# The scan's masks as whole operations, Relu with a bias column on ScalarE, and a reordered first stage

**Profile.** One profiled execution on the slowest core, in us unless ns is written; L12 is line 12 of the kernel. 1 busy time (PEld: TensorE's weight loads), 2 busy tenths in 40 slices (PEclk: granted clock), 3 DMA queues, 4 the chain that ended last, 5 costly groups with the idle time before them and its releaser, 6 DMA issues. The chain is left out here.

```text
span 2915.3 us, 50718 instructions
## 1 busy us (share of the span) xinstructions
PE 2774.8 (95%) x16392; PEld 2219.8 (76%) x16392; DVE 1948.6 (67%) x3402; ACT 1772.4 (61%) x3144; POOL 1306.6 (45%) x1227
## 2 busy tenths in 40 slices
PE   4799999999999999999999978999999999999997
PEld 3677777777777777777777766888888788787875
DVE  6567778778677677677786755666565565555665
ACT  3687787787877877877877733444443444434433
POOL 2367577576676676675766643212120211112003
PEclk7899999999999999999999979999999999999998
DMA  3222222232221212222222111101010100101001
GB/s 123 103 80 73 76 90 73 75 102 71 73 84 61 90 67 83 86 79 74 86 71 70 59 41 44 44 21 46 15 51 15 44 27 31 36 22 44 15 15 47
DMA packets 65703, 175.12 MB, mean 60 GB/s; under 512 B 15552, under 2 KB 22080, under 8 KB 65472
## 3 DMA queue, kind: packets, MB, share of 16 engines
q1 hardware_dynamic: 65472, 172.32, 17.4%
HBM read 166.65 MB, written 5.31 MB: 59 GB/s over the span
## 5 line engine op out<-in xcount | busy, mean ns | idle before, releaser
L1594 ACT ACTIVATE probs<-a_s,nmax 128x128 f32<-128x128 f32 (+3 forms) x256 | 135.5, 529 | 462.9 <-DVE nmax L1634 456.9
L840 POOL TENSOR_TENSOR M<-srow,cf 128x512 f32<-128x512 f32 x256 | 298.2, 1186 | 88.0 <-DMA srow<-scratch_s_row 83.2
L751 DVE SCALAR_TENSOR_TENSOR hs<-pj,cw,hs 128x511 f32<-128x511 f32 (+2 forms) x384 | 286.2, 745 | 22.6 <-ACT hs L683 13.5
L832 POOL TENSOR_TENSOR yb<-hst,cf 128x512 f32<-128x512 f32 x128 | 154.9, 1210 | 269.8 <-ACT hst L716 246.1
L787 DVE TENSOR_TENSOR M<-M,cbm 128x512 f32<-128x512 f32 x256 | 257.6, 1016 | 10.0 <-issue 6.8
L73 PE MATMUL ob<-wo_h,gh 128*128 128x512 f32 x512 | 251.8, 492 | 7.3 <-DVE gl L808 4.3
L1469 POOL TENSOR_TENSOR awo_l<-araw,awo_h 128x1024 fp32r<-128x1024 f32 x16 | 39.9, 2493 | 462.0 <-ACT awo_h L1465 462.0
L73 PE MATMUL pj<-xh,whs_h 128*128 128x512 f32 x512 | 212.8, 416 | 22.6 <-POOL whs_l L825 8.5
L777 DVE TENSOR_TENSOR xdt<-tb,cf 128x512 f32<-128x512 f32 x128 | 88.4, 691 | 203.1 <-issue 144.7
L1640 DVE TENSOR_TENSOR pT_l<-a_t,pT_h 128x128 fp32r<-128x128 f32 (+3 forms) x256 | 124.4, 486 | 130.2 <-ACT pT_h L1601 130.2
L75 PE MATMUL ob<-wo_h,gl 128*128 128x512 f32 x512 | 202.9, 396 | 0.0
(11 more groups left out here) (270 smaller groups left out, 8293.5 us busy)
## 6 DMA issues: line engine op xcount, KB each, us to landing
srow<-scratch_s_row SPq DMA_DIRECT2D x128, 512.0 KB, 4.8
raw<-in_scan_pieces SPq DMA_DIRECT2D x96, 512.0 KB, 3.3
araw<-in_attention_pieces SPq DMA_DIRECT2D x64, 512.0 KB, 3.2
raw<-in_bc_pieces SPq DMA_DIRECT2D x16, 256.0 KB, 2.6
scratch_coef<-coef SPq DMA_DIRECT2D x1, 2624.0 KB, 11.1
cf<-scratch_coef SPq DMA_DIRECT2D x14, 164.0 KB, 4.3
x_raw<-in_xT SPq DMA_DIRECT2D x2, 1024.0 KB, 6.5
acc<-in_x SPq DMA_DIRECT2D x1, 2048.0 KB, 16.1
```

Source lines behind the costliest of these rows:

```text
L751: dve.scalar_tensor_tensor(out[:, shift:], bank[:, 0:SEQ - shift], w[:, 3 - shift:4 - shift], out[:, shift:], ALU.mult, ALU.add).then_inc( ...
L832: pool.tensor_tensor(yb[i % 4][:, :, :], hst[i % 2][:, :, :], coef(half, SKIP, 0), ALU.mult).then_inc(skip_ready, 1)
L840: pool.tensor_tensor(M[n % 4][:, :, :], srow[i % 2][:, 4 * a:4 * a + 4, :], cf[half][:, at:at + 4].unsqueeze(2).broadcast_to([P, 4, P]), A ...
L1594: act.activation(probs[i % NZ][:, :], sb_[i % 2][:, 0:width], ACT.Exp, bias=nmax[:, i:i + 1], accum_out=rsum[:, i:i + 1]).then_inc(s_read[ ...
```

**Old kernel.**

| | us |
|---|---|
| median of three runs | 2921.1 |
| profiled execution | 2917.0 |
| its span in the trace | 2915.3 |
| TensorE (PE) busy | 2774.8 (95%) |
| VectorE (DVE) busy | 1948.6 (67%) |
| ScalarE (ACT) busy | 1772.4 (61%) |
| GpSimd (POOL) busy | 1306.6 (45%) |
| granted TensorE clock, mean | 0.979 |

**Computes.**

```python
# x: (2, 512, 512); H, P, N, G, K, CHUNK = 128, 64, 128, 8, 4, 128
proj = einsum('bsd,ed->bse', x, in_proj_w)            # gate | hs,B,C | dt
hBC = silu(causal depthwise conv(proj[hs,B,C], conv_w) + conv_b)
hs, Bm, Cm = split(hBC);  A = -exp(A_log)
dt = clip(softplus(proj[dt] + dt_bias), 0, 100)
A_cum = cumsum(dt * A within the chunk)
L = exp(segsum(dt * A))                               # L[l, s] = exp(A_cum[l] - A_cum[s]) for l >= s, else 0
Y_diag = einsum('bzlhn,bzshn,bhzls,bzshp->bzlhp', Cc, Bc, L, hs * dt)
states = einsum('bzlhn,bhzl,bzlhp->bzhpn', Bc, exp(A_cum[-1] - A_cum), hs * dt)
Y = Y_diag + Y_off(previous states) + hs * D
g = Y * silu(gate); out = grouped_rms_norm(g) * norm_w @ out_proj_w.T
```

**Change tried.** The two half masks of 4 heads become one of 8. GpSimd's subtraction is gone: ScalarE takes Relu of the row with the negated sum as a bias column, one instruction for each head (8 of 128x128), and one Exp over 128x1024; VectorE multiplies once. `SUM` is stored with its sign changed. `M` and `srow` are allocated before the first stage, and four of its tensors lie in `x_raw`. In the first stage the rows of steps 0 and 1 are loaded, and Relu and Exp of step 0 done; four projections instead of two stand ahead of the sums, the taps of two of them ahead of the rest of dt on VectorE; GpSimd splits pieces 4 and 5 only after `am`.

```diff
...
 EARLY_PROJECTIONS = [("tile", 0), ("bc", 0), ("tile", 1), ("bc", 1), ("tile", 2), ("tile", 3)]
-BEFORE_SUMS = 2
+BEFORE_DECAY, BEFORE_SUMS = 2, 4
+DECAYS = ("decay",)
+RELUS = ("relu",)
 
...
     A = S.sb("A", [P, H])
-    pre, mag, u, um1, is1, lnu, dt, am = (S.sb(name, [P, NT, H]) for name in ("pre", "mag", "u", "um1", "is1", "lnu", "dt", "am"))
+    pre, mag, u, um1 = (x_raw[:, k, :].rearrange("p (t h) -> p t h", h=H) for k in range(KD))
+    is1, lnu, dt, am = (S.sb(name, [P, NT, H]) for name in ("is1", "lnu", "dt", "am"))
     dtT, e, Ssum, expo, decay, rest = mag, mag, um1, u, is1, lnu
...
             step(dve.reciprocal(dt[:, :, :], um1[:, :, :]))
+            for what, i in EARLY_PROJECTIONS[:BEFORE_DECAY]:
+                stages(0, what, i)
             dve.wait_ge(act_done, LN_MADE)
...
             step(dve.tensor_scalar(am[:, :, :], am[:, :, :], CLAMP, None, ALU.min), "am")
-            for what, i in EARLY_PROJECTIONS[:BEFORE_SUMS]:
+            for what, i in EARLY_PROJECTIONS[BEFORE_DECAY:BEFORE_SUMS]:
                 stages(0, what, i)
...
                 sp.dma_start(cf[i][:, :], coef[:, i, :]).then_inc(cf_full[i], 16)
+            sp.wait_ge(rows_stored, 16)
+            for n in range(2):
+                stages(0, "rows", n)
             sp.dma_start(D["coef"].rearrange("g p n -> p g n"), coef[:, :, :]).then_inc(coef_stored, 16)
...
                                base=0, pattern=[[1, P]], channel_multiplier=-1).then_inc(made, 1)
-            for n in range(EARLY_PIECES):
+            for n in range(4):
+                stages(0, "split", n)
+            pool.wait_ge(vstep, done_at["am"])
+            for n in range(4, EARLY_PIECES):
                 stages(0, "split", n)
...
             pool.tensor_copy(coef[:, :, SKIP * NT * HH:(SKIP * NT + 1) * HH], rows[:, 2, :].rearrange("p (g j) -> p g j", j=HH)).then_inc(coef_ready, 1)
-            pool.wait_ge(vstep, done_at["dt"])
             pool.tensor_copy(slots(DT), grouped(dt)).then_inc(coef_ready, 1)
             pool.wait_ge(act_done, SUM_COPIED)
-            pool.tensor_copy(slots(SUM), grouped(Ssum)).then_inc(coef_ready, 1)
+            pool.tensor_scalar(slots(SUM), grouped(Ssum), -1.0, None, ALU.mult).then_inc(coef_ready, 1)
 
...
                                tots[i][:, :].rearrange("p (t g j) -> p g t j", g=2 * NG, j=HH), ACT.Exp, scale=-1.0).then_inc(coef_ready, 1)
-            for what, i in EARLY_PROJECTIONS[BEFORE_SUMS:]:
+            stages(0, *EARLY_PROJECTIONS[BEFORE_SUMS])
+            for what in RELUS:
+                stages(0, what, 0)
+            for what in DECAYS:
+                stages(0, what, 0)
+            for what, i in EARLY_PROJECTIONS[BEFORE_SUMS + 1:]:
                 stages(0, what, i)
...
            ("state", 0), ("project", -1), ("gate0", 1), ("gate", 1), ("turn", 0), ("hturn", 1)]
-ACT_SLOT = [("project", -2), ("split0", 0), ("split1", 0), ("turn", -1), ("gate", 0), ("hturn", 0), ("relu0", 1), ("relu1", 1),
-            ("tile", 0), ("bturn", 0), ("decay0", 1), ("bc", 0), ("square", -1), ("decay1", 1), ("silu", 0), ("bcsilu", 0)]
-DVE_SLOT = [("decay1", 0), ("split0", 0), ("hturn", 0), ("xdec", 0), ("project", -2), ("split1", 0), ("turn", -1), ("off", 0),
-            ("diag", 0), ("tile", 0), ("bc", 0), ("cb", 0), ("decay0", 1), ("state", 0)]
-POOL_SLOT = [("gate", -1), ("rms", -2), ("decay0", 1), ("decay1", 1), ("split0", 0), ("hturn", 0), ("carry", 0), ("split1", 0),
+ACT_SLOT = [("project", -2), ("split0", 0), ("split1", 0), ("turn", -1), ("gate", 0), ("hturn", 0), ("relu", 1),
+            ("tile", 0), ("bturn", 0), ("bc", 0), ("square", -1), ("decay", 1), ("silu", 0), ("bcsilu", 0)]
+DVE_SLOT = [("decay", 0), ("split0", 0), ("hturn", 0), ("xdec", 0), ("project", -2), ("split1", 0), ("turn", -1), ("off", 0),
+            ("diag", 0), ("tile", 0), ("bc", 0), ("cb", 0), ("state", 0)]
+POOL_SLOT = [("gate", -1), ("rms", -2), ("split0", 0), ("hturn", 0), ("carry", 0), ("split1", 0),
              ("off", 0)]
...
         BT, CTr = S.sb("BT", [P, NB, SEQ]), S.sb("CT", [P, NB, SEQ])
+        M = [S.sb(f"M{i}", [P, HH, P]) for i in range(2)]
+        srow = [S.sb(f"srow{i}", [P, HH, P]) for i in range(2)]
         pj = [S.ps(f"pj{i}") for i in range(2)]
...
 
-        def is_early(what, i):
+        def is_early(order, what, i):
+            if what in DECAYS + RELUS:
+                return order is not DVE_ORDER and i == 0
+            if what == "rows":
+                return i < 2
             if what in ("load", "split"):
...
                 if i >= 0:
-                    if not is_early(what, i):
+                    if not is_early(order, what, i):
                         stages(0, what, i)
...
                 elif what == "rows":
-                    after(sp, diff_ready, g, 2 * STEPS, 2 * (i - 2) + 1)
+                    after(sp, e_relu, g, STEPS, i - 2)
                     first = (2 * g + half_of(i)) * HH * P
...
                     after(pe, xdt_ready, g, STEPS, i)
-                    for a in range(2):
-                        after(pe, m_ready, g, 2 * STEPS, 2 * i + a)
-                        for j in range(4):
-                            h = 4 * a + j
-                            for rows in (slice(0, HP), slice(HP, P)):
-                                done = pe.matmul(yd[rows, h * HP:(h + 1) * HP], M[(2 * i + a) % 4][:, j, rows], xdt[i % 2][:, h, :],
-                                                 start=True, stop=True)
+                    after(pe, m_ready, g, STEPS, i)
+                    for h in range(HH):
+                        for rows in (slice(0, HP), slice(HP, P)):
+                            done = pe.matmul(yd[rows, h * HP:(h + 1) * HP], M[i % 2][:, h, rows], xdt[i % 2][:, h, :],
+                                             start=True, stop=True)
                     done.then_inc(yd_ready, 1)
...
                     act.activation(flat(hst[i % 2][:, :, :]), tb[:, :], ACT.Copy).then_inc(hst_ready, 1)
-                elif what in ("relu0", "relu1"):
-                    n = 2 * i + int(what[-1])
-                    after(act, diff_ready, g, 2 * STEPS, n)
-                    act.activation(flat(M[n % 4][:, :, :]), flat(M[n % 4][:, :, :]), ACT.Relu).then_inc(e_relu, 1)
-                elif what in ("decay0", "decay1"):
-                    n = 2 * i + int(what[-1])
-                    after(act, e_relu, g, 2 * STEPS, n)
-                    act.activation(flat(M[n % 4][:, :, :]), flat(M[n % 4][:, :, :]), ACT.Exp, scale=-1.0).then_inc(e_ready, 1)
+                elif what == "relu":
+                    half = half_of(i)
+                    after(act, row_full[i % 2], g, STEPS // 2, i // 2, 16)
+                    after(act, cf_full[half], g, 1, 0, 16)
+                    after(act, yd_ready, g, STEPS, i - 2)
+                    at = (SUM * NT + tile_of(i)) * HH
+                    for j in range(HH):
+                        done = act.activation(M[i % 2][:, j, :], srow[i % 2][:, j, :], ACT.Relu, bias=cf[half][:, at + j:at + j + 1])
+                    done.then_inc(e_relu, 1)
+                elif what == "decay":
+                    after(act, e_relu, g, STEPS, i)
+                    act.activation(flat(M[i % 2][:, :, :]), flat(M[i % 2][:, :, :]), ACT.Exp, scale=-1.0).then_inc(e_ready, 1)
                 elif what == "turn":
...
                     after(dve, cb_ready, g, NB, i)
-                    after(dve, m_ready, g, 2 * STEPS, 2 * (i + 3) * NZ - 1 - 2 * STEPS)
+                    after(dve, m_ready, g, STEPS, (i + 3) * NZ - 1 - STEPS)
                     dve.tensor_tensor(cbm[:, i, :, :], tb[:, :].rearrange("p (z l) -> p z l", l=P),
...
                     dve.tensor_tensor(xdec[:, :, :], heads(tb[:, :]), coef(half_of(i), DT_DECAY, tile_of(i)), ALU.mult).then_inc(xdec_ready, 1)
-                elif what in ("decay0", "decay1"):
-                    n = 2 * i + int(what[-1])
+                elif what == "decay":
                     b = (i // NZ) % 2
-                    after(dve, e_ready, g, 2 * STEPS, n)
+                    after(dve, e_ready, g, STEPS, i)
                     after(dve, cb_read, g, NB, b)
-                    dve.tensor_tensor(M[n % 4][:, :, :], M[n % 4][:, :, :], cbm[:, b, i % NZ, :].unsqueeze(1).broadcast_to([P, 4, P]),
+                    dve.tensor_tensor(M[i % 2][:, :, :], M[i % 2][:, :, :], cbm[:, b, i % NZ, :].unsqueeze(1).broadcast_to([P, HH, P]),
                                       ALU.mult).then_inc(m_ready, 1)
...
                     pool.tensor_tensor(yb[i % 4][:, :, :], hst[i % 2][:, :, :], coef(half, SKIP, 0), ALU.mult).then_inc(skip_ready, 1)
-                elif what in ("decay0", "decay1"):
-                    a = int(what[-1])
-                    n, half = 2 * i + a, half_of(i)
-                    after(pool, row_full[i % 2], g, STEPS // 2, i // 2, 16)
-                    after(pool, cf_full[half], g, 1, 0, 16)
-                    after(pool, yd_ready, g, STEPS, i - 2)
```

(10 more changed lines are left out.)

**Predicted.** TensorE was taken to set the scan's pace; the opening's 13.5 us less about 2 made minus 11, 2 us taken back, giving 2912 us, between 2901 and 2922, faster with 0.72.

**Effect.** Faster: a run takes 0.76% less time than it did.

The kernel after the change takes 2898.36 us (median of 4 runs, 2895.16 to 2901.31), the kernel before 2920.27 us; the ratio is 0.9924, 95% interval 0.9912 to 0.9937. That is 21.9 us less, more than forecast and outside the stated range.

A forecast was written before the change was run, and what follows sets the result against it.

The forecast's parts named there:

- the opening: First stage up to the first C B^T: TensorE's waits shrink, 13.5 us less about 2, passing to the end as minus 11.
- the scan: Steady stretch paced by TensorE, a step about 12.4 us: nothing won there, 2 us taken back for late transposes.
- The term for the boundary: End of the first stage: rows, Relu and Exp of step 0 done before it, boundary at 76 to 80 us, not 85.7.
- the 2 us for a later am: Opening: about 2 us taken off the 13.5 us shift because the decay exponents (am) come later.
- late copy of B: Behind the block boundary: TensorE's 6.8 us wait exists because this copy stands behind two Relus that wait for GpSimd.
- GpSimd's own wait for the rows: Opening: GpSimd, for which the two Relus wait, itself waits for rows of the cumulative sum; no separate size.
- ScalarE's 0.9 us more a step: Scan: eight Relus at 0.25 us take 2.0 us against 1.15, within 2.7 us of idle time, off TensorE's path.
- 2 us were taken back for steps with two weight splits: Scan: 2 us off the gain for transposes that wait for a later Silu in these steps.
- late Silus: Scan steps with splits: Silu ends about 0.9 us later, and TensorE's transpose follows it by little over 1 us.
- The other side: Scan: TensorE stands 0.3 us in half of 128 steps, opening yields only 7 us, giving 2933 us; slower had 0.09.

**Why the prediction was wrong.**

**The main cause lies outside what was forecast.** The forecast was 2912 us, minus 9, from the opening and the scan alone; the time fell by 21.9 us. In the profiles the opening and the scan together brought 1.9 us (17.3 gained, 15.4 given back), and the stage behind the scan, with the attention, 15.6 us, though none of its lines was changed. ScalarE's program had become 168 instructions longer ahead of its attention loop, and the loop of 309 instructions came to lie so that it is not fetched again each round: five fetches a round before, none after, a round of 132.8 us against 130.0. The kernel before with 41 more idle instructions on ScalarE and nothing else took 2902.7 us, 18.2 less; with 129 more it took 2929.6; the kernel after with 89 more took 2924.1, 25.8 over the kernel after. So the change itself is worth about 4 to 6 us: with the loop in a good place in both 2902.7 against 2898.4 us, in a bad place in both 2929.6 against 2924.1, and the executions of one kernel lie 2 to 11 us apart. It is a gain and a loss: with the loop in a good place, the new masks with the old opening took 2915.9 us, 13.1 more than the old masks with it, and the new opening took 17.5 off again. The step that failed is one that the forecast never wrote down: that stages whose code is not touched keep their time. It put this term at nothing; it measured 15.6 us in the profiles, and 18.2 us where it was the only change. The Trainium skill ("Runtime: NRT & Kernel Launch", Instruction fetch mechanics) says that a taken branch to a target outside the window held costs a fetch before execution goes on; the 2.06 us at the top of each round, with three of its five fetches beside them, agree.

**The opening: TensorE's waits of 13.4 us for am (dt times A), and of 5.7 and 6.8 us at and behind the end of the first stage, were to shrink; 13.5 us less 2 made minus 11.** Right in mechanism, too small. The first product C B^T came at 75.63 us instead of 93.49, 17.9 us earlier, and the first transpose of the gated output (gb) 17.3. Of TensorE's waits only the 6.8 us behind the boundary fell, to 0.67, and that for am is gone; the one at the boundary itself grew from 5.7 to 7.7. The term for the boundary was mis-sized: it fell at 74.1 us instead of 85.7, where 76 to 80 was said; the last early projection was done on TensorE at 66.4 us instead of 80.1. And the 2 us for a later am did not exist: am was done at 47.6 us against 48.5 before, since without GpSimd's splits beside them the two operations of 3.25 us took 1.23 each (3.25 again with the old opening put back). ScalarE's wait of 6.2 us for GpSimd, named as the reason of the late copy of B, is gone; of GpSimd's own wait for the rows, which the forecast added, the trace puts only 1.7 us down to their DMA. With the old opening put back under the new masks, C B^T stood at 91.85 us and the kernel took 2915.9 us, 17.5 more.

**The scan: ScalarE's 0.9 us more a step were to lie nowhere on TensorE's path.** This step was wrong, though 2 us were taken back for steps with two weight splits. The Relus cost 1.3 us more a step (2.44 against 1.16), where 0.9 was estimated: the forecast's own figures gave 0.3 us for each, it used 0.25, and each took 0.30. In the steps 1 and 9 of each group's 16 (from its first gb to its second, and from its ninth to its tenth), at whose start ScalarE also splits two pieces of output weights, VectorE waits for these splits and makes gl, the low part of the gated output, late, and the output projection waits for gl: 0.47 us in step 1 and 0.37 in step 9, 6.8 us over the scan, not by late Silus as the forecast had it. Step 9 is the time of the Relus: one wide Relu in their place, with as many instructions, brought it back from 12.5 to 12.14 us in every group. Step 1 is the joining of the Exps: the whole Exp must wait for the B and C projection, where the first half used to run ahead of it; with the Exp moved ahead, step 1 was 14.89 us again, as before the change, and step 9 did not move.

**The turns of the group loop** were not in the forecast. Step 10 holds the branch back to the top: at the turns to groups 5, 6 and 7 (from 0) it took 13.4, 13.9 and 13.1 us before, 16.2, 16.9 and 15.1 after. Summed over six turns the kernel after lost 8.0 us in the profiled execution (timelines of ScalarE and TensorE at the turn to group 5):

```profile
1015.20 1.15 ACT L693 ACTIVATE wbc_h<-raw 128x512 fp32r<-128x512 f32 x2 [2.50 <-issue]
...
1015.87 0.49 PE L73 MATMUL pj<-xh,whs_h 128*128 128x512 f32 x1 [2.19 <-issue]
```

The same six turns cost 1.4 us more than before with 89 instructions added, 7.3 with the Exp moved, 6.2 with the old opening, 2.4 with the wide Relu, and about nothing in both lengthened kernels before (0.4 and -0.5). Two things in the traces go with the slow ones. Of the 48 turns in the eight profiles, 15 took 13.83 to 16.85 us, and in each of these two fetches of 16 KB on queue 8 start within 1.3 us of each other, in the 2 us before the step's first transpose; the other 33 took 12.85 to 13.78 us, and none has such a pair. The kernel after has three such turns, the kernel before one. And the five turns over 16 us, two of them in the kernel after, are those in which the granted clock fell to half, from 2.4 to 1.2 GHz, for 3.4 us, after TensorE had stood 2.05 to 2.83 us. The step at the turns to groups 4, 5 and 7 in the kernel after (length, busy PE, PEld, DVE, ACT, POOL; clock, DMA share, GB/s):

```profile
809.98:823.14 13.16, 12.40 (x81) 9.30 (x80) 10.14 (x13) 11.50 (x22) 9.26 (x10) 1.00 0.35 122
1012.64:1028.85 16.21, 14.02 (x81) 10.27 (x80) 11.24 (x13) 11.59 (x22) 9.24 (x10) 0.89 0.30 99
1424.68:1439.79 15.11, 12.43 (x82) 9.30 (x80) 10.16 (x13) 11.47 (x22) 9.45 (x10) 1.00 0.31 106
```

At the lower clock TensorE is busy 1.6 us longer for the same work. That a fetch under way holds up the one that the branch needs fits the pairs, but no run moved them, and each kernel has one profile; whether the same turns are slow in its other executions, and why the clock fell in some long turns and not in others, stays open.

**The other side**, a slower kernel because TensorE stands 0.3 us in half of the steps, was not far off in kind: in the profiles the scan's 15.4 us took back nearly all that the opening gained, by other waits than the one it named.

**What to carry to other kernels.**

When a change alters the number of instructions ahead of a loop, compare the time of every stage that it did not touch before crediting the change with anything, and put waits that are already met ahead of the loop as a control: here such a pad alone was worth 18 us, and a measured gain of 22 us held about 4 to 6 of its own. Count what a joined operation must wait for, not only its length: one Exp for two saved time on the engine (1.06 us against 0.63 twice) and cost 0.47 us in the step where the first half used to fill a wait. When work moves to an engine with 20% of idle time, look at the step in which that engine has its largest extra load, not at the mean.

**What the runs showed of the hardware.**

- An engine's loop of 309 instructions can be kept or fetched again in each round, by where it begins. Counted from the kernel before, with 0, 129 or 257 more instructions ahead of it (the last is the kernel after with 89 added) ScalarE's loop stalled 2 to 4.4 us at the top of each round, with five fetches of 8 KB; with 41 or 168 more it did not. Such a stall is shown as "issue" (2.06 us), or is put down to another engine (4.39 us to a projection, behind which the same item did not wait in other runs).
- Where TensorE's group loop turns, the step took 13.83 to 16.85 us when two fetches of 16 KB started within 1.3 us of each other just before it (15 turns), and 12.85 to 13.78 us otherwise (33 turns).
- What replaces a wide Relu costs 1.3 us more: eight Relus of 128x128 take 2.44 us back to back, about 0.30 us each, though each is recorded at 0.392 (they overlap); one of 128x1024 takes 1.15.
- Two of VectorE's operations of 128x1024 from and to SBUF took 3.25 us each beside GpSimd's splits, in two kernels, and 1.23 us each without them.
